# Four transformer layers on one core: the first layer's adapters as one stage, conditions behind the sums, loads inside other stages

### What is the reference?

```python
h = bi_wkv(r=x, k=fside, v=fside, w, u, time_emb=cond)
#   = sigmoid(x) * gain(fside, w, u, cond): the gain does not depend on x
x = x + attention(h)          # or x + ffn(h)
# layer 0 ffn: softmax over 8 experts, the largest one is kept,
#   out = gate * (h @ A[e].T) @ Bw[e].T, rank 64 per expert, times 64/16
# layers 1 and 2: 64 routed experts; layer 3: a ternary SwiGLU
```

### What was edited?

One stage, `adapters`, does the first layer's gates, inner products, sums and the condition of the next layer. Gates are written into four groups of 32 columns, so that the transposed gates lie in four row tiles of TensorE and the matmuls that spread them use 8 rows of each. `add_product` walks the four quarters of the sums by halves of the tokens, and where a `Condition` is given, ScalarE and VectorE condition each quarter behind its sum. Loads are issued and awaited in stages that compute. The gains' pieces are shared over the lead of both attentions too. The output is stored in quarters.

```diff
+    def share(self, n, slots):
+        return range(n * self.steps() // slots, (n + 1) * self.steps() // slots)
...
-def apply_condition(nc, m, name, i, tok=False):
+def apply_condition(nc, m, name, i, tok=False, issue=(), landed=()):
     with Stage(nc, name) as st:
         sig = st.sb("sig", [P, CT, NT])
         sig_ready, h_ready, turned = st.sem("sig"), st.sem("h"), st.sem("turned")
         tp = st.ps("tp", [P, TT, C]) if tok else None
         with nc.Block() as block:
+            @block.sync
+            def _(sp):
+                for weights in issue:
+                    weights.issue(sp)
+                for weights in landed:
+                    weights.landed(sp)
...
-    def start(self, *pairs):
+    def hold(self, *pairs):
+        self.pairs = pairs
         self.loaded = [self.sem(f"loaded{i}") for i in range(len(pairs))]
-        with self.nc.Block() as block:
-            @block.sync
-            def _(sp):
-                for (tile, src), loaded in zip(pairs, self.loaded):
-                    sp.dma_start(tile, src).then_inc(loaded, 16)
-        with self.nc.Block() as block:
-            @block.sync
-            def _(sp):
-                for loaded in self.loaded:
-                    sp.wait_ge(loaded, 16)
+    def issue(self, sp):
+        for (tile, source), loaded in zip(self.pairs, self.loaded):
+            sp.dma_start(tile, source).then_inc(loaded, 16)
+    def landed(self, sp):
+        for loaded in self.loaded:
+            sp.wait_ge(loaded, 16)
...
-                    if beside is not None and step >= 0:
-                        for n in range(step * beside.steps() // SLOTS, (step + 1) * beside.steps() // SLOTS):
+                    if beside is not None:
+                        for n in beside.share(step - steps.start, len(steps)):
                             beside.scalar(act, n)
...
+QUARTERS = [(o, h) for h in range(NT // HALF) for o in range(CT)]
+class Condition:
+    def __init__(self, st, m, i, tok, fetched):
+        self.m, self.i, self.tok, self.fetched = m, i, tok, fetched
+        self.sig = st.sb("sig", [P, CT, NT])
+        self.tp = st.ps("tp", [P, TT, C]) if tok else None
+        self.s_sig, self.s_h, self.s_rows = (st.sem(n) for n in ("condition_sig", "condition_h", "condition_rows"))
+    def scalar(self, act, s_x):
+        m, per = self.m, TT * HALF // NT
+        def keep(h):
+            act.wait_ge(self.s_rows, h + 1)
+            act.activation(m.tok[:, h * per:(h + 1) * per, :], self.tp[:, h * per:(h + 1) * per, :], ACT.Copy)
+        act.preload_act_table(ACT.Sigmoid)
+        for n, (o, h) in enumerate(QUARTERS):
+            t = slice(h * HALF, (h + 1) * HALF)
+            act.wait_ge(s_x, n + 1)
+            act.activation(self.sig[:, o, t], m.xT[:, o, t], ACT.Sigmoid).then_inc(self.s_sig, 1)
+        if self.tok:
+            for h in range(NT // HALF):
+                keep(h)
+    def vector(self, dve, n):
+        m, (o, h) = self.m, QUARTERS[n]
+        t = slice(h * HALF, (h + 1) * HALF)
+        if n == 0 and self.fetched is not None:
+            dve.wait_ge(self.fetched, 16)
+        dve.wait_ge(self.s_sig, n + 1)
+        dve.tensor_tensor(m.hT[:, o, t], self.sig[:, o, t], m.gain[:, self.i, o, t], ALU.mult).then_inc(self.s_h, 1)
+    def tensor(self, pe):
+        m, per = self.m, TT * HALF // NT
+        for h in range(NT // HALF if self.tok else 0):
+            pe.wait_ge(self.s_h, CT * (h + 1))
+            for j in range(h * per, (h + 1) * per):
+                for ct in range(CT):
+                    last = pe.transpose(self.tp[:, j, ct * P:(ct + 1) * P], m.hT[:, ct, j * P:(j + 1) * P], m.ident[:, :])
+            last.then_inc(self.s_rows, 1)
+def add_product(nc, m, name, w, x, bias=None, mean=None, out=None, condition=None, tok=False, fetched=None):
     kts = w.shape[1]
     with Stage(nc, name) as st:
         acc = st.ps("acc", [P, CT, NT])
+        s_sum, own_dve, s_added, s_stored = (st.sem(n) for n in ("sum", "own_dve", "added", "stored"))
         scaled = st.sb("scaled", [P, 2, HALF])
+        behind = None if condition is None else Condition(st, m, condition, tok, fetched)
         with nc.Block() as block:
+            @block.sync
+            def _(sp):
+                if out is not None:
+                    for n, (o, h) in enumerate(QUARTERS):
+                        t = slice(h * HALF, (h + 1) * HALF)
+                        sp.wait_ge(s_added, n + 1)
+                        sp.dma_start(out[:, o, t], m.xT[:, o, t]).then_inc(s_stored, 16)
+                    sp.wait_ge(s_stored, 16 * len(QUARTERS))
             @block.tensor
             def _(pe):
+                for o, h in QUARTERS:
+                    t = slice(h * HALF, (h + 1) * HALF)
+                    for k in range(kts):
+                        last = pe.matmul(acc[:, o, t], w[:, k, o * P:(o + 1) * P], x[:, k, t],
+                                         start=k == 0, stop=k == kts - 1)
+                    last.then_inc(s_sum, 1)
+                if behind is not None:
+                    behind.tensor(pe)
+            @block.scalar
+            def _(act):
+                if behind is not None:
+                    behind.scalar(act, s_added)
             @block.vector
             def _(dve):
                 own = Tally(dve, own_dve)
+                for n, (o, h) in enumerate(QUARTERS):
+                    t = slice(h * HALF, (h + 1) * HALF)
+                    dve.wait_ge(s_sum, n + 1)
+                    if mean is not None:
+                        own.link(dve.scalar_tensor_tensor(out=scaled[:, n % 2], in0=acc[:, o, t], scalar=mean,
+                                                          in1=m.inv_row[:, t], op0=ALU.mult, op1=ALU.mult))
+                        dve.tensor_tensor(m.xT[:, o, t], m.xT[:, o, t], scaled[:, n % 2], ALU.add).then_inc(s_added, 1)
+                    else:
+                        dve.scalar_tensor_tensor(out=m.xT[:, o, t], in0=acc[:, o, t], scalar=bias[:, o:o + 1],
+                                                 in1=m.xT[:, o, t], op0=ALU.add, op1=ALU.add).then_inc(s_added, 1)
+                    if behind is not None and n:
+                        behind.vector(dve, n - 1)
+                if behind is not None:
+                    behind.vector(dve, len(QUARTERS) - 1)
...
-def argmax_gates(nc, m, name, w_g, select, gates):
+def adapters(nc, m, name, w, condition, issue):
+    halves = [slice(h * HALF, (h + 1) * HALF) for h in range(2)]
+    pieces = [(h, g) for h in range(2) for g in range(4)]
     with Stage(nc, name) as st:
         lg, ex = st.sb("lg", [P, TT, L0_E]), st.sb("ex", [P, TT, L0_E])
+        spread = st.sb("spread", [P, TT, 4, 32])
         top, tot = st.sb("top", [P, TT, 1]), st.sb("tot", [P, TT, 1])
+        gateT, inner = st.sb("gateT", [P, NT]), st.sb("inner", [P, 4, NT])
+        banks = st.ps("banks", [P, 8, HALF])
+        logits = banks[:, 0, 0:TT * L0_E].rearrange("p (t e) -> p t e", e=L0_E)
+        raw, turned = banks[:, 1:3, :], banks[:, 3:5, :].rearrange("p b t -> p (b t)")
+        wide = [[banks[:, b, :] for b in (5, 6, 7, 0)], [banks[:, b, :] for b in (1, 2, 3, 4)]]
+        down = [banks[:, b, :] for b in (5, 6, 7, 0)]
+        behind = Condition(st, m, condition, False, None)
+        (own_dve, s_cleared, s_logits, s_shift, s_exp, s_gate, s_turned, s_raw, s_moved, s_wide, s_inner, s_sum,
+         s_added) = (st.sem(n) for n in ("own_dve", "cleared", "logits", "shifted", "exp", "gate", "turned", "raw", "raw_moved",
+                                         "wide", "inner", "sum", "added"))
+        s_copied = [st.sem(f"copied{h}") for h in range(2)]
         with nc.Block() as block:
+            @block.gpsimd
+            def _(pool):
+                pool.memset(spread[:, :, :, :], 0.0).then_inc(s_cleared, 1)
+            @block.sync
+            def _(sp):
+                for weights in issue:
+                    weights.issue(sp)
             @block.tensor
             def _(pe):
+                def multiply(n):
+                    h, g = pieces[n]
+                    if n >= 2:
+                        pe.wait_ge(s_moved, n - 1)
+                    for ct in range(CT):
+                        last = pe.matmul(raw[:, n % 2, :], w.w_a[:, ct, g * P:(g + 1) * P], m.hT[:, ct, halves[h]],
+                                         start=ct == 0, stop=ct == CT - 1)
+                    last.then_inc(s_raw, 1)
+                def widen(h):
+                    pe.wait_ge(s_copied[h], 1)
+                    if h:
+                        pe.wait_ge(s_copied[0], 1)
+                        pe.wait_ge(s_moved, len(pieces))
+                    for g in range(4):
+                        of = slice(32 * g, 32 * g + L0_E)
+                        last = pe.matmul(wide[h][g], w.select[of, :], gateT[of, halves[h]], start=True, stop=True)
+                    last.then_inc(s_wide, 1)
                 for j in range(TT):
                     for ct in range(CT):
```

(149 more changed lines are left out.)

146 lines of the change are left out of this document (32 added, 114 removed).

### Where does the old version spend its time?

How to read it: one execution, slowest core, us unless ns; L and a number is a source line. 1 busy time by engine, 2 the same in 40 slices (tenths; PEclk the granted TensorE clock), 3 DMA queues, 4 the chain that set the end, 5 groups by cost and what they waited for, 6 DMA issues and landing times. The chain is left out here.

```text
span 1571.2 us, 17417 instructions
## 1 busy us (share of the span) xinstructions
PE 1045.5 (67%) x5542; PEld 665.0 (42%) x5546; DVE 975.2 (62%) x1980; ACT 568.1 (36%) x1337; POOL 350.4 (22%) x288
## 2 busy tenths in 40 slices
PE   0176675398798888987566767026176875599855
PEld 0144343233455455544343554013165554466433
DVE  7659997226888999888546224746844332244366
ACT  5225654102555456556441430111022220145453
POOL 0000000003222322221003750620177772000031
PEclk9968875589999999999778988666598997799988
DMA  9300000300100100000053972025076774200000
GB/s 375 128 2 2 2 2 1 135 0 8 40 2 14 41 1 14 1 0 1 31 205 106 340 252 93 1 74 188 26 234 206 236 230 171 78 3 3 1 0 28
DMA packets 46781, 128.55 MB, mean 82 GB/s; under 512 B 8419, under 2 KB 14267, under 8 KB 44483
## 3 DMA queue, kind: packets, MB, share of 16 engines
q1 hardware_dynamic: 35939, 95.96, 17.5%
q0 software_dynamic: 10752, 31.47, 6.3%
HBM read 94.77 MB, written 32.90 MB: 81 GB/s over the span
## 5 line engine op out<-in xcount | busy, mean ns | idle before, releaser
L1311 POOL DMA_INDIRECT l_moe_got<-routed_rows,l_moe_get x96 | 99.5, 1037 | 247.3 <-DVE l_moe_get L1572 218.7
L1137 POOL TENSOR_TENSOR l_attn_k<-tok 128x512 f32<-128x512 f32 x32 | 51.6, 1612 | 376.8 <-DVE tok L1164 376.8
L1586 DVE CAST l_moe_put<-l_moe_got 64x1 uint32<-64x1 f32 (+1 forms) x128 | 19.3, 151 | 156.2 <-ACT l_moe_half L1480 98.6
L1377 PE MATMUL l_moe_banks<-l_moe_xsT,l_moe_wt 128*88 128x128 f32 (+1 forms) x768 | 110.2, 291 | 0.0
L1320 POOL DMA_INDIRECT routed_out<-l_moe_y,l_moe_put x96 | 96.4, 1004 | 39.0 <-issue 23.8
L1473 ACT ACTIVATE l_moe_xsT<-l_moe_banks 128x256 f32<-128x256 f32 x96 | 36.7, 382 | 175.4 <-PE l_moe_banks L1366 175.2
L1377 PEld LDWEIGHTS l_moe_banks<-l_moe_xsT,l_moe_wt 128*88 128x88 f32 (+1 forms) x768 | 99.7, 183 | 0.5 <-issue 0.4
L1104 ACT ACTIVATE l_attn_probs<-l_attn_banks,l_attn_bias 128x128 f32<-128x128 f32 (+1 forms) x128 | 52.8, 420 | 125.4 <-DVE l_attn_bias L1175 125.2
L1366 PE MATMUL l_moe_banks<-ident,l_moe_got 128*128 128x128 f32 x192 | 44.4, 316 | 68.5 <-DMA l_moe_got<-routed_rows,l_moe_get 65.9
L304 DVE TENSOR_TENSOR_SCAN gains_f<-gains_dec,gains_f 128x256 f32<-128x256 f32 x128 | 89.2, 756 | 0.3
L1164 DVE TENSOR_TENSOR tok<-l_attn_banks,l_attn_sin 64x512 f32<-64x512 f32 x128 | 88.1, 688 | 1.7
(11 more groups left out here) (335 smaller groups left out, 2653.0 us busy)
## 6 DMA issues: line engine op xcount, KB each, us to landing
l_moe_wt<-in_l_w_e SPq DMA_DIRECT2D x64, 304.0 KB, 3.7
l_moe_wt<-in_l_w_e SPq DMA_DIRECT2D x32, 512.0 KB, 5.1
routed_out<-arrivals_zeros SPq DMA_DIRECT2D x28, 512.0 KB, 14.8
l_moe_wt<-routed_out SPq DMA_DIRECT2D x8, 1024.0 KB, 4.9
l_moe_wt<-routed_out SPq DMA_DIRECT2D x8, 768.0 KB, 6.2
l1a_w_q<-in_l_w_q SPq DMA_DIRECT2D x4, 512.0 KB, 5.7
l1a_w_k<-in_l_w_k SPq DMA_DIRECT2D x4, 512.0 KB, 7.0
l1a_w_v<-in_l_w_v SPq DMA_DIRECT2D x4, 512.0 KB, 7.5
```

What stands on the lines that cost most here:

```text
L1137: pool.tensor_tensor(qk["qk".index(kind)][:, u % 2, h, :], straight[:, n % 2, :], crossed[:, n % 2, :], ALU.add).then_inc(s_pos, 1)
L1311: pool.indirect_dma_start(got[:, u % RING, :], None, routed.rows, bass.IndirectOffsetOnAxis(ap=get[:, u:u + 1], axis=0)).then_inc(gathered ...
L1377: last = pe.matmul(banks[0:rows_i, 2 + u % 2, n * P:(n + 1) * P], wt[:, u % ring, at:at + rows_i], xsT[:, u % 2, ct, :], start=ct == 0, st ...
```

### How fast was the old version?

| | before |
|---|---|
| time, median of 3 | 1583.0 us |
| profiled execution | 1572.53 us, span 1571.2 us |
| busy: TensorE, VectorE, ScalarE, GpSimd | 1045.5, 975.2, 568.1, 350.4 us |
| mean granted clock of TensorE | 0.848 of 2.4 GHz |

### What did the forecast say?

The prediction took the kernel as a chain of stages where each boundary's width counts in full. 26 + 12 + 6 + 5.5 + 3.5 + 3.5 + 11 = 67 us, off 1583, gave 1516 us, range 1498 to 1538.

### What happened to the run time?

Change in run time: -4.7%.

The changed kernel took 1509.8 us (median of 4 runs, 1506.4 to 1513.0) against 1584.4 us for the kernel before beside it (4 runs, 1580.5 to 1587.1): a ratio of 0.9531, with a 95% interval of 0.950 to 0.956, faster by about 75 us. The profiled execution took 1510.54 us. The one of before (1572.53 us) was among the shortest of its kernel, so the two traces differ by 62.1 us only: 1571.2 against 1509.1.

What follows compares the result with a forecast made beforehand.

Steps and rivals of the forecast that it cites:

- the boundary ahead of the second experts: From the last sum to the first routing matmul, 17.6 us: with loads moved and the condition in quarters, 12 us less.
- that of the first: The boundary ahead of the first experts: 6 us less.
- the last quantisation: The boundary ahead of the last quantisation: 5.5 us less.
- two empty stages: Boundaries where empty stages go: 2.5 and 1 us less, 3.5 us in the sum.
- The store of the output: At the store of the output: 3.5 us less.
- The first feed-forward part: Last attention sum to the next layer's first matmul, 82 us: the chain ends at 335 instead of 360.8, 26 us less.
- The condition: Start of the chain in the first layer's feed-forward part: condition ready at 283 us.
- turning the gates: In the first layer's feed-forward chain, between inner products and spreading: turning takes 2 us.
- tail and barrier: End of the first layer's feed-forward chain, after the sums: 5 us.
- Spreading in four row tiles: In the first layer's feed-forward part: spreading the gates takes 4 us instead of 14.0 us.
- The gains in the lead: Seven of 43 shares, some 17 us of VectorE, move into the first attention's lead: 9 us back, 2 in the second.
- The strongest other side: Gains delay the lead's score matmuls by 17 us, fused stage stays at low clock: 1592 us; chance of slower 0.03.

### Why was the prediction right in its total, and where its terms were off?

1516 us was predicted, with a range from 1498 to 1538; 1509.8 us was measured. The main cause is the one it named, a chain of stages in which a boundary's width counts in full. With the loads issued alone again, and four conditions as stages of their own again, the kernel took 1548.0 us; the changed kernel on the same chip took 1500.8, and the kernel before 1581.8. So 47 of 81 us came from work that had stood alone at boundaries. The trace shows it there: from the last sum ahead of the second experts to the first routing matmul 4.64 us after the change, 17.6 before. Of the other 34 us the traces put about 18 to the fused stage of the first feed-forward part and, roughly, 11 to the gains' place. Undone singly, the two cost 11 and 12 us in time against 1509.8 us, 20 and 21 against 1500.8.

**The boundaries: right in kind, a little small.** The prediction gave 12 us to the boundary ahead of the second experts, 6 to that of the first, 5.5 to the last quantisation, and 3.5 to two empty stages. The traces show 13.0, 6.7, 6.2 and 7.7. The empty stages were the term most mis-sized: 4.6 and 3.1 us where 2.5 and 1 were expected. The store of the output gave 2.4 us instead of 3.5. The Trainium skill, "DMA: Bandwidth & Descriptors", section "Rules for kernel authors", advises to issue a transfer early, compute, and wait for its semaphore late. The traces agree: with 12 issues in a block of their own ahead of the second experts (1013.59 to 1019.39 us) that boundary was 11.5 us wide, against 4.64.

**The first feed-forward part: 26 us forecast, 35.8 in the traces.** The chain, from the last attention sum to the next layer's first matmul, was added from the right pieces, nearly all on the cautious side. The condition, expected to be ready at 283 us, was at 279.85 (1.1 us of that because the attention ended earlier); inner products 20 us were 17.2; turning the gates 2 us was 1.04; spreading 4 us was 2.28; tail and barrier 5 us were 2.4. Logits (6.97) and sums (14.00) came as forecast. The 11 us of transfers that the prediction read in the old stretch are 9.0 us of issues (280.45 to 289.47); 10.6 us is the whole time from the last sum's end to the condition's table load. With gates, inner products and sums put back as separate stages, the stretch from the first gate matmul to the last sum was 59.5 us against 41.6: that is what the fusing does, about 18 us in the trace. The rest of the 35.8 is mostly the loads and the two conditions at its ends, already in the 47: with these put back, its two boundaries were 14 us wider.

**Spreading in four row tiles.** 14.02 us became 2.28. A factor of 2 is the clock: in a stage of their own the 16 matmuls ran at a granted clock of 0.50 (14.02 us, with the stages put back), and in the fused stage, behind inner products, at 1.00. At the full clock 14.02 us would be 7.01 by halving, an estimate; it fits the sums, whose 32 matmuls, also of 512 columns, took 14.00 us at 1.00. That leaves a factor of 3.07 to the tiles; the tiles alone weren't run. The Trainium skill, "TensorE: Matmul & The Clock Gate", section "Measured speedup vs the span model", gives a measured speedup of 3.07 for four row tiles of 32 rows with 512 columns. With 8 of the 32 rows in use, the estimate from these traces comes to the same: 7.01 by halving over 2.28 us measured.

**The gains in the lead: 9 and 2 us forecast, about 11 found, but not in the first pair of traces.** The gains' pieces are shared over the first steps of both attentions too, where VectorE had mostly idled. The first pair of traces showed 1.7 and 2.3 us for it. With the gains back in the later steps alone the kernel took 1522.2 us, 12.4 more than the changed kernel on another occasion. The mean of six traces with the gains in the lead and that of two without differ by 8 us in the first attention and by 3 in the second. The 8 is rough, as single traces of the first attention spread over as much: 167.8 us at a granted clock of 0.79, 177.2 at 0.73. So the one pair was misleading, and the agreement with 9 and 2 may be partly luck. Of the work, 17 us of VectorE were to move into the first attention's lead; VectorE did 10.5 us more there.

**The strongest other side did not happen.** It was that the gains would delay each step of the lead by 17 us in all, and the fused stage stay at the low clock: 1592 us. The lead grew by 2.3 us, from 25.1 to 27.4, with 10.5 us more work of VectorE in it, since VectorE had been idle there for most of the time. In the fused stage the clock was 0.50 up to 290.5 us, 0.85 in the mean of the next 5.9 us and 1.00 from 296.4 us on.

**What no step foresaw.** In the first trace the two expert stages were 4.8 and 5.2 us longer than before; in a second trace of the changed kernel 2.7 and 2.0. The moved loads are not the reason: with them out of the stages the second experts took 288.2 us, against 289.2 with them. Of the 5.2 us, 4.2 lie behind the stage's last scatter, where results are read back from memory: 46.5 us from it to the last sum, against 42.3 before and 42.4 in the second trace of the changed kernel. So these 4.2 us differ between two executions of the same kernel. The first experts' 32 routing matmuls took 7.06 us instead of 5.56; the cause of the rest stays open. So the total was close partly because misses cancelled: boundaries and fused stage gave 72 us in the traces where 56.5 were forecast, and other stages took some of it back.

### What carries over to other kernels?

Where a kernel is a chain of stages with a barrier at each end, look first at what is done between the last sum and the next first matmul: transfers issued, a table loaded, an elementwise pass over the whole tile. Putting the pass behind each quarter of the sum and the issues into a stage that computes gave 47 of 81 us here, without one matmul less. Matmuls of 8 rows cost a sixth here once they lay in four row tiles and between matmuls that already ran at the full clock: a factor of 2 from the clock and the rest, by that estimate, from the tiles.

### What did the runs show of the hardware?

- 6.97 us of 8-column matmuls and 14.02 us of 8-row ones, back to back, ran at a granted clock of 0.50 throughout, that is 1.2 of 2.4 GHz. In the fused stage the inner products of 128 x 512 began at 0.50 too; the mean clock was 0.85 from 290.5 to 296.4 us and 1.00 from there on. With the spreading in a stage of its own, the inner products behind it began at 0.50 again.
- One SyncE issue took 0.33 to 0.69 us, and the next mostly began 0.47 us after it: 12 issues took 5.8 us.
- The same instructions of the first attention took 167.8 us at a mean granted clock of 0.79, 177.2 us at 0.73 and, with the gains placed otherwise, 186.2 us at 0.71. The changed kernel was 1509.8 us on one occasion and 1500.8 on another. A gain of under some 10 us in that attention cannot be read from one pair of traces here.
- The read-back at the end of the second experts took 42.3 us before, and 46.5 and 42.4 us in two traces of the changed kernel.
